# Building 12 of 51 groups of edge rows by one-hot products instead of indirect gathers

### What is the reference?

```python
# N = 3125 nodes, 128 features, E = 103125 edges sorted by dst (loops included)
h = relu(layernorm(x)); x = x + L0(h, edges, edge_weight, ...)
h = relu(layernorm(x)); x = x + L1(h, edges, mlp_w1, mlp_b1, mlp_w2, mlp_b2, conv_w, conv_b)
h = relu(layernorm(x)); x = x + L2(h, edges, edge_type_200, rel_emb, W_lin, W_attn)
h = relu(layernorm(x)); x = x + L3(h, edges)

def L1(x, edge_index, mlp_w1, mlp_b1, mlp_w2, mlp_b2, conv_w, conv_b):
    row, col = edge_index
    edge_feat = concatenate([x[row], x[col]], axis=-1)
    h = gelu(edge_feat @ mlp_w1 + mlp_b1, approximate=False)      # 64 hidden
    edge_weight = sigmoid(h @ mlp_w2 + mlp_b2)[:, 0]
    # n more loops of weight 1 are appended, then
    deg = segment_sum(ew_f, col_f); dinv = rsqrt(deg)
    out = segment_sum((x @ conv_w)[row_f] * (dinv[row_f] * ew_f * dinv[col_f])[:, None], col_f)
    return out + conv_b
```

### Which lines change?

Every fourth group of edges (3, 7, ..., 47) is no longer gathered. All P rows are kept in SBUF as two f16 parts, as five tiles `t` of 125 partitions with five ranges `a` side by side, so a node number is 625 a + 125 t + partition. The position within a range (`r_rows`) is broadcast to 125 partitions; VectorE compares it with five iotas to make one-hot matrices, TensorE multiplies them with the tiles (20 products of 320 columns for two columns of 128 edges, into the two banks of `wide`), ScalarE copies range 0 out, and VectorE overwrites it by mask with ranges 1 to 4. ScalarE's queue writes the finished half group of 8 columns to `p_flat`. Four half groups are made ahead of the first step; the rest, two half groups in each of the steps 0 to 9, in pieces between the other work. To free space, the f16 strips are stored chunk by chunk in another layout, x is read back at the start of the second pass, one bank serves the type look-up instead of two, and P is scaled by a power of two that GELU's `scale` undoes.

```diff
+PEG = range(3, 51, 4)
+PLG = [c for c in range(GC) if c not in PEG]
+NH = 2 * len(PEG)
+AHEAD = 4
+        OH = [stream[0:TP, free + i * 1280:free + (i + 1) * 1280].bitcast(F16).rearrange("p (t c e) -> p t c e", t=NT, c=4)
+              for i in range(2)]
+        free += 2 * 1280
+        PH = [stream[:, free + 1024 + i * 512:free + 1024 + (i + 1) * 512].rearrange("p (t f) -> p t f", f=HID) for i in range(2)]
+        PT = tbf[0:TP, 0:NA * NT * HID].bitcast(F16).rearrange("p (t w n) -> p t w n", t=NT, w=2)
+        RB = [tbf[0:TP, 1600 + i * 512:1600 + (i + 1) * 512].bitcast(F16) for i in range(2)]
+        psl = stream[0:TP, 4096:4096 + NA * NT * HID]
+        PS = psl.rearrange("p (a t f) -> p t a f", a=NA, t=NT)
+        jF, jA, jR = (stream[:, 5696 + i * NH * 8:5696 + (i + 1) * NH * 8] for i in range(3))
+        jT = stream[0:NH * 4, 6400:6400 + P].bitcast(F16).rearrange("p (k e) -> p k e", k=2)
+        wide = ctx.enter_context(nc.psum_tensor("wide", [P, 2, 512], F32))
+        bank += [wide[:, i, :] for i in range(2)]
-        strips = nc.dram_tensor("strips", (PB, P, B2 * P), F16).ap()
+        strips = nc.dram_tensor("strips", (PB, P, CPB, CW * B2), F16).ap()
+        r_rows = nc.dram_tensor("r_rows", (NH, 8 * P), F16).ap()
@@ SyncE @@
+                sp.dma_start(psl.rearrange("p (m f) -> p m f", f=HID), p_tab[0:N, :].rearrange("(m p) f -> p m f", p=TP)).then_inc(pt_loaded, 16)
...
+                for j, c in enumerate(PLG):
+                    sp.wait_ge(p_got[j % 4], 16 * GT * (j // 4 + 1))
+                    sp.dma_start(flat[c], PG[j % 4].rearrange("p t f -> p (t f)")).then_inc(p_put[j % 4], 16)
...
+                    if k == 2:
+                        sp.wait_ge(types_done, 1)
+                        sp.wait_ge(n_put[1], 16 * NCH // 2)
+                        sp.dma_start(xf, x_spill).then_inc(x_back, 16)
@@ GpSimd @@
-                    u = c % 4
-                    if c >= 4:
-                        pool.wait_ge(p_put[u], 16 * (c // 4))
+                    j = PLG.index(c)
+                    if j >= 4:
+                        pool.wait_ge(p_put[j % 4], 16 * (j // 4))
                     for t in range(GT):
-                        pool.indirect_dma_start(out=PG[u][:, t, :], out_offset=None, in_=p_tab,
-                                                in_offset=bass.IndirectOffsetOnAxis(ap=idxA[:, c, t:t + 1], axis=0)).then_inc(p_got[u], 16)
+                        pool.indirect_dma_start(out=PG[j % 4][:, t, :], out_offset=None, in_=p_tab,
+                                                in_offset=bass.IndirectOffsetOnAxis(ap=idxA[:, c, t:t + 1], axis=0)).then_inc(p_got[j % 4], 16)
 
                 def slots(b):
 
                     if b >= 2:
                         pool.wait_ge(blk_used, b - 1)
                     ready = min(2 * b + 4, GC)
+                    n = sum(c < ready for c in PLG)
                     for u in range(4):
-                        pool.wait_ge(p_put[u], 16 * ((ready - u + 3) // 4))
+                        pool.wait_ge(p_put[u], 16 * ((n - u + 3) // 4))
+                    for u in range(2):
+                        pool.wait_ge(h_put[u], 16 * (ready - n))
                     pool.indirect_dma_start(out=GB[b % 2], out_offset=None, in_=p_flat[0:ready * P * GT, :],
                                             in_offset=bass.IndirectOffsetOnAxis(ap=rowI[:, b:b + 1], axis=0)).then_inc(blk_got[b % 2], 16)
 
                 for c in range(4):
-                    gather(c)
+                    if c in PLG:
+                        gather(c)
@@ ScalarE @@
-                    if c == 0 and k >= 2:
-                        act.wait_ge(strip_put[k % 2], 16 * (k // 2))
+                    if i >= 2:
+                        act.wait_ge(n_put[i % 2], 16 * (i // 2))
                     for j in range(2):
-                        m = act.copy(SB[k % 2][:, :, c * CW + j * 8:c * CW + j * 8 + 8],
+                        m = act.copy(SC[i % 2][:, :, j * 8:j * 8 + 8],
                                      bank[2 + j][:, 0:8 * B2].rearrange("p (d x) -> p x d", x=B2))
                     m.then_inc(n_saved, 1)
                     act.wait_ge(a_saved, i + 1)
                     act.dma_start(strips1[k, :, c, :], AC[i % 2].rearrange("p x d -> p (x d)")).then_inc(a_put[i % 2], 16)
-                    if c == CPB - 1:
-                        act.wait_ge(n_saved, i + 1)
-                        act.dma_start(strips[k], SB[k % 2].rearrange("p x d -> p (x d)")).then_inc(strip_put[k % 2], 16)
+                    act.wait_ge(n_saved, i + 1)
+                    act.dma_start(strips[k, :, c, :], SC[i % 2].rearrange("p x d -> p (x d)")).then_inc(n_put[i % 2], 16)
+
+                def fetch_rows(h):
+                    act.dma_start(RB[h % 2], r_rows[h:h + 1, :].broadcast_to([TP, 8 * P])).then_inc(rb_got[h % 2], 16)
+
+                def first_rows(h, i):
+
+                    if i == 0 and h >= 2:
+                        act.wait_ge(h_put[h % 2], 16 * (h // 2))
+                    act.wait_ge(row_built, 4 * h + i + 1)
+                    act.copy(PH[h % 2][:, 2 * i:2 * i + 2, :], wide[:, :, 0:HID]).then_inc(row_first, 1)
+
+                def put_rows(h):
+
+                    act.wait_ge(row_done, 4 * h + 4)
+                    act.dma_start(flat[PEG[h // 2], :, (h % 2) * 8 * HID:(h % 2 + 1) * 8 * HID],
+                                  PH[h % 2].rearrange("p t f -> p (t f)")).then_inc(h_put[h % 2], 16)
+                    if h + 2 < NH:
+                        fetch_rows(h + 2)
 
                 def gelu(b):
                     act.wait_ge(blk_added, b + 1)
-                    act.activation(GB[b % 2], GB[b % 2], ACT.Gelu).then_inc(blk_gelu, 1)
+                    act.activation(GB[b % 2], GB[b % 2], ACT.Gelu, scale=psc[:, 1:2]).then_inc(blk_gelu, 1)
...
+                act.wait_ge(r_stored, 16)
+                fetch_rows(0)
+                fetch_rows(1)
+                for h in range(AHEAD):
+                    for i in range(4):
+                        first_rows(h, i)
+                    put_rows(h)
@@ TensorE @@
+                def rows_by_hot(h, i, first=False):
+
+                    if i % 2 == 0:
+                        pe.wait_ge(oh_made, h * 2 + (i // 2 + 1))
+                    if not first:
+                        pe.wait_ge(row_done, h * 4 + i)
+                    for j in range(2):
+                        for t in range(NT):
+                            for w in range(2):
+                                m = pe.matmul(wide[:, j, 0:NA * HID], OH[i // 2][:, t, i % 2 * 2 + j, :], PT[:, t, w, :],
+                                              start=(t == 0 and w == 0), stop=(t == NT - 1 and w == 1))
+                    m.then_inc(row_built, 1)
+                    if i % 2:
+                        pe.nop().then_inc(oh_used, 1)
@@ VectorE @@
+                def hot_rows(h, j):
+
+                    g = 2 * h + j
+                    if j == 0:
+                        v.wait_ge(rb_got[h % 2], 16 * (h // 2 + 1))
+                    if g >= 2:
+                        v.wait_ge(oh_used, g - 1)
+                    for t in range(NT):
+                        m = v.tensor_scalar(OH[j][:, t].rearrange("p c e -> p (c e)"), RB[h % 2][:, j * 4 * P:(j + 1) * 4 * P],
+                                            iota5[0:TP, t:t + 1], None, ALU.is_equal)
+                    m.then_inc(oh_made, 1)
+
+                def pick_rows(h, i):
+
+                    t = (h % 2) * 8 + 2 * i
+                    v.wait_ge(row_first, 4 * h + i + 1)
+                    for a in range(1, NA):
+                        link(v.copy_predicated(PH[h % 2][:, 2 * i:2 * i + 2, :],
+                                               MK[:, a - 1, h // 2, t:t + 2, None].broadcast_to([P, 2, HID]),
+                                               wide[:, :, a * HID:(a + 1) * HID]))
+                    v.nop().then_inc(row_done, 1)
+                for h in range(AHEAD):
+                    for i in range(4):
+                        if i % 2 == 0:
+                            hot_rows(h, i // 2)
+                        if i > 0:
+                            pick_rows(h, i - 1)
+                    pick_rows(h, 3)
+
+                for t in range(2):
+                    types(t)
+                    take(t)
                 for k in range(PB):
                     last = k == PB - 1
                     a, b = 2 * k, 2 * k + 1
+                    h = 2 * k + AHEAD
+                    more = h < NH
                     add(a)
-                    for c in range(4):
-                        if k > 0:
-                            pair_chunk((k - 1) * CPB + 4 + c)
-                        if c == 1:
-                            if not last:
-                                types(2 * k + 2)
-                            scale(a)
-                        if c == 2:
-                            logits(a)
-                            if not last:
```

(128 more changed lines are left out.)

141 lines of the change are left out of this document (94 added, 47 removed).

### What does the profiler show before the change?

The page is one execution under the profiler, slowest core; times in us unless marked ns, Lnnn a source line. Parts: engine busy times, 40 slices in busy tenths (PEclk is TensorE's granted clock), DMA queues, the critical chain, the costliest instruction groups (busy, mean ns, idle before and its releaser), DMA issues.

```text
span 2626.4 us, 55377 instructions
## 1 busy us (share of the span) xinstructions
PE 1294.8 (49%) x23806; PEld 1206.9 (46%) x23806; DVE 1454.3 (55%) x1775; ACT 556.6 (21%) x1027; POOL 911.3 (35%) x926
## 2 busy tenths in 40 slices
PE   2217999520001212122112212148977768999499
PEld 2117999520001212122112212147867758999388
DVE  8759999571053545445453635542359994443532
ACT  0003333210012323223222322341000003443100
POOL 0371000007777777777777777300000000000000
PEclk9967999855555555555555555558985558999799
DMA  2016777013237776777767776986748768995476
GB/s 57 10 29 269 291 289 289 26 56 102 81 91 251 255 238 221 238 251 240 242 225 249 238 250 208 278 319 259 294 181 277 273 244 301 317 318 179 174 262 241
DMA packets 146910, 565.58 MB, mean 215 GB/s; under 512 B 40254, under 2 KB 44934, under 8 KB 136656
## 3 DMA queue, kind: packets, MB, share of 16 engines
q1 hardware_dynamic: 79400, 328.50, 34.2%
q10 hardware_dynamic: 35256, 153.37, 17.0%
q0 software_dynamic: 32112, 81.68, 11.6%
HBM read 392.04 MB, written 171.41 MB: 215 GB/s over the span
## 4 chain that ended last, share of the span: by engine, by line
POOL 33%; PE 23%; DVE 21%; issue 16%; DMA 5%; DVEq 1%; ACT 1%; POOLq 0%; ACTq 0%; SPq 0%
POOL LH L516 16%; POOL STR L516 8%; POOL AGG L516 7%; PE bank L890 6%; PE bank L938 6%; PE bank L1037 5%; DVE HW L1281 4%; PE bank L880 3%; DMA strips<-rT 2%; DVE rT L1697 2%; DVE LH L1295 2%; DVE STR L1689 2%; DVE LH L1214 2%; DVE LH L1683 1%; DVE c L1118 1%
## 5 line engine op out<-in xcount | busy, mean ns | idle before, releaser
L516 POOL DMA_INDIRECT LH<-p_tab,idxA x416 | 409.7, 985 | 507.5 <-DMA p_tab<-STR 381.0
L1551 DVE TENSOR_TENSOR STR<-STR,bank 128x4096 f32<-128x4096 f32 x25 | 110.5, 4421 | 508.8 <-DMA STR<-p_flat,rowI 508.7
L890 PE MATMUL bank<-TB,STR 128*128 128x128 f32 x2600 | 339.8, 283 | 0.0
L963 PE MATMUL bank<-HW,LH 128*128 128x50 f16 x2240 | 97.0, 211 | 449.6 <-DVE HW L1585 400.1
L890 PEld LDWEIGHTS bank<-TB,STR 128*128 128x128 f32 x2600 | 307.3, 193 | 0.0
L963 PEld LDWEIGHTS bank<-HW,LH 128*128 128x128 f16 x2240 | 89.0, 114 | 457.9 <-DVE HW L1585 349.2
L1281 DVE TENSOR_TENSOR HW<-LH,W 128x1600 f16<-128x1600 f16 x208 | 211.8, 1018 | 132.5 <-DMA LH<-hots 104.6
L628 ACT COPY STR<-bank 128x400 f32<-128x400 f32 x416 | 184.3, 495 | 315.8 <-PE bank L880 315.8
L880 PE MATMUL bank<-HW,LH 128*128 128x50 f16 x6656 | 213.1, 187 | 46.7 <-DVE HW L1281 26.4
L880 PEld LDWEIGHTS bank<-HW,LH 128*128 128x128 f16 x6656 | 200.2, 98 | 64.8 <-DVE HW L1281 34.4
L516 POOL DMA_INDIRECT STR<-p_tab,idxA x208 | 204.0, 981 | 63.4 <-issue 63.4
(11 more groups left out here) (225 smaller groups left out, 2149.1 us busy)
## 6 DMA issues: line engine op xcount, KB each, us to landing
hots<-LH SPq DMA_DIRECT2D x104, 712.0 KB, 3.1
LH<-hots SPq DMA_DIRECT2D x104, 712.0 KB, 5.0
STR<-lo_dram SPq DMA_DIRECT2D x104, 512.0 KB, 4.6
LH<-hots ACTq DMA_DIRECT2D x70, 712.0 KB
strips<-rT ACTq DMA_DIRECT2D x104, 400.0 KB
STR<-strips SPq DMA_DIRECT2D x13, 3200.0 KB, 10.5
STR<-strips SPq DMA_DIRECT2D x26, 1600.0 KB, 7.0
loP<-hots ACTq DMA_DIRECT2D x34, 712.0 KB
```

The costliest lines, as they stand in the source:

```text
L516: pool.indirect_dma_start(out=PG[u][:, t, :], out_offset=None, in_=p_tab, in_offset=bass.IndirectOffsetOnAxis(ap=idxA[:, c, t:t + 1], axis ...
L890: return pe.matmul(bank[4 + par][:, q * F:(q + 1) * F], STR[:, par, q, h, :], TB[:, h, :], start=(h == 0), stop=(h == B - 1))
L963: m = pe.matmul(bank[d // 8][:, (d % 8) * B2:(d % 8 + 1) * B2], LOg[u][:, d, :], HW[c % 2][:, d, w, :], start=(w == 0), stop=(w == 1))
L1551: v.tensor_tensor(slots(q), slots(q), bank[6][:, None, q * HID:(q + 1) * HID].broadcast_to([P, SLOT, HID]), ALU.add).then_inc(blk_added, 1)
```

### How fast was the old version?

| | |
|---|---|
| time, median of 3 runs | 2630.51 us (2623.78 to 2631.95) |
| the profiled execution's own time | 2628.16 us |
| its span | 2626.4 us |
| mean granted TensorE clock | 0.704 |
| PE busy | 1294.8 us (49%) |
| DVE busy | 1454.3 us (55%) |
| ACT busy | 556.6 us (21%) |
| POOL busy | 911.3 us (35%) |
| chain that ended last | POOL 33%; PE 23%; DVE 21%; issue 16%; DMA 5% |

### Did it help?

The kernel now needs 5.6% less time.

The changed kernel takes 2481.53 us (median of 4 runs, 2476.67 to 2484.92) against 2628.76 us of the kernel before beside it; the ratio is 0.944, with a 95% interval of 0.9417 to 0.9464. That is 147 us less. The profiled execution took 2476.67 us.

A forecast was written before the change was run, and what follows sets the result against it. GpSimd's gathers set the pace before, VectorE after: 480 us busy, 183 added, 90 for picks, 120 of other waits, 50 for slot gathers, about 920 against 1,100 us. Saving 160 to 180 us gave 2470 us, range 2405 to 2550.

The forecast's parts named there:

- Gathers away are worth 240 us if nothing else limits: GpSimd in the edge stage: 192 gathers fewer at about 1.25 us each, 240 us less unless something else limits.
- Something else will limit, and it is VectorE: Edge stage: VectorE needs about 920 us, GpSimd's remaining gathers 820 to 860 us, so the saving is about 160 to 180 us.
- VectorE's work: VectorE in the stage: about 480 us busy before, plus 125 us of predicated copies and 58 us of comparisons, 183 us added.
- About 1 us of exposed waiting per pick, 80 to 100 us in all: Single-buffered `wide` banks: each pick's round of TensorE, ScalarE and VectorE exposes about 1 us of VectorE waiting, 80 to 100 us.
- The stage's other waits, 120 us and 50 us more for slot gathers: VectorE in the stage: 120 us of existing waits, for GELU and hot matrices, and some 50 us more for slot gathers.
- x comes back later and costs 5 to 10 us; the rest beside the gathers is free: Behind the last slot gather: the tail of pair stores and table loads stays; x's later return costs some 5 to 10 us.
- The way to the other side: Edge stage: half-clock TensorE, eight 10.5 us rounds filling two blocks' 84 us, first block delayed: 2640 us; slower had chance 0.05.
- TensorE's clock: One-hot products on TensorE: about 5 us a pick at the half clock; the clock may rise with load, helping a little.

### Why was the prediction right?

The forecast was 2470 us, in a range of 2405 to 2550; 2481.5 us was measured, 147 us below before. The main cause: GpSimd's gathers were the pace of the edge stage; with 192 of them away VectorE's chain of work and waits for picks is the pace, 64 us above the floor that is left without one-hot work. A pick is the four predicated copies on VectorE that finish two columns of edges. Step by step: the other parts of the change alone took 2649 us (+22); with the gathers away on top of them, their rows filled by 12 plain transfers and no one-hot work, the kernel took 2417 us (-232); with the one-hot work 2481.5 us (+64).

- **Gathers away are worth 240 us if nothing else limits.** Right: 232 us between the kernel with all gathers (2649 us) and the one without these 192 (2417 us), 1.21 us each. The 649 gathers that remain were to take 820 to 860 us; without one-hot work all but the last had ended 839 us after the first began, and the last, a slot gather, began at 874 us after a wait of 36 us for VectorE.
- **Something else will limit, and it is VectorE.** Right, and shown by cutting: with half of the products the kernel took 2428 us, with one predicated copy in four 2426 us, with both 2424 us. Each cut alone comes near the floor, so only 55 to 65 us were above it. In the trace the add of Q stopped waiting for slot gathers (509 us before, none after), and GpSimd began to wait for VectorE: 102 us in the changed kernel, 49, 44 and 34 us with the cuts, 36 us without one-hot work, 303 us with the picks placed side by side. It is not VectorE's busy time alone that counts, as half of the products on TensorE gave 53 us.
- **VectorE's work.** 480 us busy before and 183 us added, 663 us; measured between first gather and last slot gather were 474 and 666 us. The predicated copies came at 1.30 us for four, as charged. The comparisons were sized 0.24 us and cost 0.31 us each from start to start (five in 1.54 us), 74 us busy in all and not 58: 2,048 elements took 0.747 us, so a quarter of the elements took 0.4 of the time, and the price had too little of what doesn't shrink with them. The Trainium skill (VectorE: DVE Perf Modes, the section on the TRN2 errata) gives a fixed term of about 150 cycles as measured, where its table has 58; an estimate from that page for 512 elements at four per cycle is 0.29 us, and the trace, with 0.31 us, agrees with the larger term.
- **About 1 us of exposed waiting per pick, 80 to 100 us in all.** Too low for the 96 picks: 156 us, 1.6 us each. 103 us fell in the ten steps (80 picks), 53 us in the half groups made ahead of the first step, where VectorE had been idle before and the first add started only 1.5 us later (723.5 against 722.0 us).
- **The stage's other waits, 120 us and 50 us more for slot gathers.** Too high: VectorE waited for no slot gather at all, and in the steps only about 24 us for hot matrices and 4 us for GELU. It stood idle for 271 us in the stage (84 us ahead of the first add, 187 us from there on), 156 us of it for picks and 115 us for all else, against 90 and 170 us in the forecast. These two errors offset each other, and that is luck: the total came out at 937 us against 920, and the stage became 160 us shorter (1097 us before), the low end of the 160 to 180 us of the forecast.
- **x comes back later and costs 5 to 10 us; the rest beside the gathers is free.** Behind the last slot gather the changed kernel takes 8 us more (945 against 937 us), as much as was charged, but x is only part of it: TensorE waited 2.4 us for the strip load that its return delays. The rest was not free. All the parts beside the one-hot work cost 22 us when run alone, of which 8 us lie between the first and the last block. There one gather took 987 ns in the mean against 978 ns before, 7 to 8 us over 841 gathers; in the changed kernel it took 994 ns. That the greater number of strip stores (208 and not 117) causes this is possible and not shown. How much of the 22 us is still paid where VectorE sets the pace was not measured, so the 11 us that the forecast lacks can't be put down to them.
- **The way to the other side** (TensorE at the half clock, eight rounds of 10.5 us fill the time of two blocks, the first block late, 2640 us) did not come: a round that nothing covered took 4.6 us (3.34 us of waiting and 1.30 us of copies), and the first add was 1.5 us late. But exposed rounds alone can lose the gain. With the four picks of a half group side by side and not a single operation more, the kernel took 2673 us, slower than before by 1.5%. VectorE's busy time was unchanged; its waits for picks in the steps rose from 103 to 252 us. Of the 149 us more, the round of 3.3 us and the products that now started behind the waits of the pair chunks both have a part. So the placement carries the change: in this other order the one-hot rows lose everything that the gathers gave.
- **TensorE's clock.** It was granted 0.54 in the stage before and 0.77 after, as the busy time rose from 207 to 504 us (in the forecast's rows TensorE was a fifth busy, not a quarter). A pick's 20 products took 2.89 us where 1.00 was granted (2.4 GHz) and 4.8 us where a stretch of 7.5 us of idle lay before and 0.58 was granted, that is mostly 1.2 GHz. The forecast had 5 us a pick and counted the clock as a small help. How much it gave was not measured by itself; the run with half of the products shows only that shorter rounds turn into time. By the Trainium skill (TensorE: Matmul & The Clock Gate, Back-to-back issue gap), whose formula is for isolated products, 20 products of 320 columns take an estimated 2.7 us at the full clock and 5.3 us at the half one. The trace is 0.2 us above the first, and its 4.8 us, with part of the products at the full clock, lies between the two.

### What carries over to other kernels?

Work taken off the engine that sets the pace is worth its full time only down to the next engine's sum; add up that sum from rows (its busy time, the added work and the waits of the new round) before trusting the first number. A round through three engines with a single buffer between them costs its latency wherever the consumer has nothing else to do, so its steps belong behind operations longer than the round (here 4.4 us against a wait of 3.3 us); the same operations in one place cost 191 us. And what is changed only to make room (a layout, smaller stores, a later load) is to be priced too: here 22 us when run alone.

### What did the runs show of the hardware?

- The predicated copy of 128 fp32 elements from PSUM under a broadcast byte mask took 299 ns in the mean, next to 292 ns of a plain 128-element two-input operation; four that wait for each other took 1.30 us.
- GpSimd's indirect gathers kept it busy for about 76 us in 100 us wherever it did not wait, with a DMA share of 0.29 (kernel before) as with one of 0.93 (both cuts); the 0.30 us between two gathers stood in every kernel.
- With all one-hot work and 192 gathers left out, at a mean DMA share of 0.79 (600 to 1500 us), ScalarE waited 229 us for its 400 KB strip stores to land (47 times, up to 16.3 us); the same stores in the kernel with all gathers and the new layout, at a share of 0.67 (600 to 1730 us), cost it 97 us (31 times, up to 11.2 us). The share alone doesn't tell: in the changed kernel, at 0.78, ScalarE waited 19 us for them (600 to 1560 us). That the transfers would be the next limit, 64 us below the one that was reached, is likely and not shown.
